# Three blocks of a fused two-layer kernel joined into one, with the weight splits and statistics of the second attention placed elsewhere

### What is the reference?

```python
# layer 0: x += tanh(g_xattn[0]) * mlstm(LN(x), ctx);  x += tanh(g_ffn[0]) * moe0(LN(x))
for i in range(2):                                   # two shared experts, every token
    shared += silu(xf @ sw1[i].T) * (xf @ sw3[i].T) @ sw2[i].T
rw, sel = top_k(xf @ router_w.T + expert_bias, 2);  rw = softmax(rw)
out = sum_e combine[:, e] * ffn_e(xf) + shared       # 8 routed experts, hidden 512
# layer 1: 16 heads of width 16, keys and values from ctx
q, k, v = heads(LN(x) @ Wq.T + bq), heads(ctx @ Wk.T + bk), heads(ctx @ Wv.T + bv)
x += tanh(g_xattn[1]) * softmax(q @ k.T / 4 + (mask - 1) * 10000) @ v
# then 16 small experts (4 chosen per token, in groups) and one shared expert of hidden 512
```

### What does the change do?

The shared experts, the tiles and the attention with its feed forward become one block: only semaphores order them. The scratch tiles of the last eight units of the shared experts move to another buffer, so that the rest of expert 1's weights is loaded beside those units. The first token tile is loaded once 28 of the 32 units are done. The loads of attention weights, keys and masks go from the second tile to the last one, and the memsets of the value tiles to the start of the tiles' stage. ACT waits for the stored results before it writes the keys of chunk 1. GpSimd splits blocks 0 and 1 in quarters, at slots 2 to 5 and 7 to 10. The statistics of chunks 2 and 3 are taken in slot 0, their scales in slot 1. Functions' new arguments (`block`, `sems`, `before`, `ones_ready`) are left out below where they are only handed on.

```diff
...
 LATE_COLS = 3 * HID
+LAST_FIRST_BLOCK = NSH0 * HT * NCH - HT
...
         oT_ready, back_ready, o_ready, added = sem("oT_ready"), sem("back_ready"), sem("o_ready"), sem("added")
-        block = ctx.enter_context(nc.Block())
         V_NTH = (1, 3, 2, 4)
...
         def _(pool):
-            for p in range(2):
-                pool.memset(v1[p][:], 0.0)
-            pool.drain()
-            for p in range(2):
-                pool.memset(v1[p][:, :, :, DH1:DH1 + 1], 1.0)
-            pool.drain().then_inc(ones_ready, 1)
...
             split(rw_raw[:], rw[:, 0].rearrange("p k e -> p (k e)"), rw[:, 1].rearrange("p k e -> p (k e)"))
-            pool.wait_ge(raw_loaded[0], 16)
-            split(raw[0][:], *blocks[0])
+            def quarter(b, n):
+                pool.wait_ge(raw_loaded[0], 16 * (b + 1))
+                cols = slice(n * WN // 4, (n + 1) * WN // 4)
+                whi, wlo = blocks[b]
+                pool.tensor_tensor(whi[:, cols], raw[0][:, cols], cst[:, C_ONE:C_ONE + 1].broadcast_to([128, WN // 4]), ALU.mult)
+                pool.drain()
+                last = pool.tensor_tensor(wlo[:, cols], raw[0][:, cols], whi[:, cols].bitcast(F32), ALU.subtract)
+                if n == 3:
+                    last.then_inc(split_done, 1)
             for s in range(B):
-                if s == 6:
-                    pool.wait_ge(raw_loaded[0], 32)
-                    split(raw[0][:], *blocks[1])
+                if 2 <= s < 6:
+                    quarter(0, s - 2)
+                elif 7 <= s < 11:
+                    quarter(1, s - 7)
                 pool.wait_ge(o_ready, s + 1)
...
+            for p in range(2):
+                act.wait_ge(y_stored[p], 16 * ((NT + 1 - p) // 2))
             for n in range(2):
...
             normalise2(1)
-            deviation2(2)
-            deviation2(3)
             for n in range(2):
...
                     keep_out(s - 1)
+                if s == 0:
+                    deviation2(2)
+                    deviation2(3)
             for u in range(NU):
...
             normalise2(0)
+            keep((0, "x", 1))
             for n in range(2):
                 keep((1, "v", n))
-            keep((0, "x", 1))
-            for c in range(1, NCH):
-                statistics2(c)
-                if c == 2:
-                    scale2(1)
-                    normalise2(1)
-            scale2(2)
-            scale2(3)
+            statistics2(1)
+            scale2(1)
+            normalise2(1)
             for s in range(B + 2):
...
                     keep_turned(s - 1, 1)
+                if s == 1:
+                    scale2(2)
+                    scale2(3)
                 if s in (1, CH + 1):
...
                     soft(s, 1)
+                if s == 0:
+                    statistics2(2)
+                    statistics2(3)
                 keep(early)
...
         sb = lambda n, s, d=F32: ctx.enter_context(nc.sbuf_tensor("f_" + n, s, d))
-        sem = lambda n: ctx.enter_context(nc.semaphore("f_" + n))
+        sem = lambda n: sems.enter_context(nc.semaphore("f_" + n))
         pb = lambda n: ctx.enter_context(nc.psum_tensor("f_" + n, [128, 512], F32))
...
+        with nc.sbuf_tensor("f_plain2", [128, 3 * 512], F32) as plain2:
+            pass
         xhi, xlo = sb("xhi", [128, KT, T], F32R), sb("xlo", [128, KT, T], F32R)
         hhi, hlo = two(sb, "hhi", [128, 512], F32R), two(sb, "hlo", [128, 512], F32R)
-        act_g, hid = [plain[0], plain[1]], [plain[2], sb("hid1", [128, 512])[:]]
+        hid1 = sb("hid1", [128, 512])[:]
+        plain2 = [plain2[:, 512 * n:512 * (n + 1)] for n in range(3)]
+        act_of = lambda u: (plain2 if u >= NU - U else plain)[u % 2]
+        hid_of = lambda u: hid1 if u % 2 else (plain2 if u >= NU - U else plain)[2]
         hrstd = sb("hrstd", [128, B])
...
         w_loaded = sem("w_loaded")
-        block = ctx.enter_context(nc.Block())
...
             sp.dma_start(W[:, 1, 0:LATE_COLS], w_dram[NSH0 + 1, :, 0:LATE_COLS]).then_inc(w_loaded, 16)
-            sp.wait_ge(w_loaded, 16 * E0)
+            sp.wait_ge(hlo_ready, NU - U)
+            sp.dma_start(W[:, 1, LATE_COLS:WN], w_dram[NSH0 + 1, :, LATE_COLS:WN]).then_inc(w_loaded, 16)
...
                 act.wait_ge(gu_ready, u + 1)
-                act.activation(act_g[u % 2], gate[u % 2][:], ACT.Silu).then_inc(silu_ready, 1)
+                act.activation(act_of(u), gate[u % 2][:], ACT.Silu).then_inc(silu_ready, 1)
...
                 wait(act, h_used, u - 1)
-                act.copy(hhi[u % 2][:], hid[u % 2]).then_inc(hhi_ready, 1)
+                act.copy(hhi[u % 2][:], hid_of(u)).then_inc(hhi_ready, 1)
...
                 dve.wait_ge(silu_ready, u + 1)
-                dve.tensor_tensor(hid[q], act_g[q], up[q][:], ALU.mult).then_inc(gu_free, 1)
+                dve.tensor_tensor(hid_of(u), act_of(u), up[q][:], ALU.mult).then_inc(gu_free, 1)
                 dve.drain().then_inc(hid_ready, 1)
...
                 dve.wait_ge(hhi_ready, u + 1)
-                dve.scalar_tensor_tensor(hlo[q][:], hid[q], 1.0, hhi[q][:].bitcast(F32), ALU.mult, ALU.subtract).then_inc(hlo_ready, 1)
+                dve.scalar_tensor_tensor(hlo[q][:], hid_of(u), 1.0, hhi[q][:].bitcast(F32), ALU.mult, ALU.subtract).then_inc(hlo_ready, 1)
...
                     experts_of_tiles()
-            for half in range(2):
-                add_half(NCH - 1, half)
...
-def routed_tiles(nc, W, w_dram, xg_dram, y_dram, tile_expert, cst, y_stored, later):
...
+        def add_last(dve):
+            for j in range(CH):
+                last = dve.scalar_tensor_tensor(X[:, (NCH - 1) * CH + j, :],
+                                                y_bank[(2 * NCH - 2 + j // 2) % 3][:, (j % 2) * D:(j % 2 + 1) * D],
+                                                tanh_col, X[:, (NCH - 1) * CH + j, :], ALU.mult, ALU.add)
+            last.then_inc(y_free, 2)
+        return add_last, w_loaded, choice_done, h_used, y_free
...
+def routed_tiles(nc, block, sems, W, xg_dram, y_dram, tile_expert, cst, y_stored, later, before):
...
+    add_last, w_loaded, choice_done, h_used, y_free = before
...
         sb = lambda n, s, d=F32: ctx.enter_context(nc.sbuf_tensor("t_" + n, s, d))
-        sem = lambda n: ctx.enter_context(nc.semaphore("t_" + n))
+        sem = lambda n: sems.enter_context(nc.semaphore("t_" + n))
         pb = lambda n: ctx.enter_context(nc.psum_tensor("t_" + n, [128, 512], F32))
...
         xT = two(sb, "xT", [128, KT, 128])
+        y = two(sb, "y", [128, D])
         act_g = two(sb, "act_g", [128, HID])
         hidT = two(sb, "hidT", [128, HT, 128])
-        y = two(sb, "y", [128, D])
         gate, up, y_ps = two(pb, "gate"), two(pb, "up"), two(pb, "y_ps")
         x_turned, h_turned = pb("x_turned"), pb("h_turned")
-        late_up, late_down = sem("late_up"), sem("late_down")
         x_loaded = two(sem, "x_loaded")
...
         dest_ready, sent = sem("dest_ready"), sem("sent")
-        block = ctx.enter_context(nc.Block())
...
                 sp.dma_start(x[p][:], xg_dram[ds(i * 128, 128), :]).then_inc(x_loaded[p], 16)
-                if isinstance(i, int) and i == 0:
-                    for cols, loaded in ((slice(LATE_COLS, DOWN_COLS), late_up), (slice(DOWN_COLS, WN), late_down)):
-                        sp.dma_start(W[:, 1, cols], w_dram[NSH0 + 1, :, cols]).then_inc(loaded, 16)
-                elif isinstance(i, int) and i == 1:
+                if isinstance(i, int) and i == NT - 1:
                     for dst, src, loaded in later:
...
+            sp.wait_ge(h_used, LAST_FIRST_BLOCK)
             over(sp, load)
...
                 if isinstance(i, int) and i == 0:
-                    pe.wait_ge(late_down, 16)
+                    pe.wait_ge(y_free, 2 * NCH)
                 pe.wait_ge(hidT_ready, i + 1)
...
             turn_x(0, 0, 1)
+            pe.wait_ge(choice_done, 1)
+            pe.wait_ge(w_loaded, 16 * (E0 + 1))
             e0 = expert(0)
             product(0, 0, gate, 0, gate_ready, e0)
-            pe.wait_ge(late_up, 16)
             product(0, 0, up, 1, up_ready, e0)
...
             keep_x(0, 0)
+            dve.wait_ge(h_used, NSH0 * HT * NCH)
+            add_last(dve)
             keep_x(1, 1)
...
                                         for n in ("y_stored", "k_loaded", "m_loaded"))
-        w_loaded = ctx.enter_context(nc.semaphore("p_w_loaded"))
+        w_loaded, ones_ready = (ctx.enter_context(nc.semaphore(n)) for n in ("p_w_loaded", "p_ones_ready"))
         later = [(t["w"][:], wqkv.rearrange("w p k n -> p w k n"), w_loaded), (t["bqk"][:], bqk, w_loaded),
...
                          raw1_loaded, dead)
-                shared_feed_forward(nc, X, XN, plain, W, w0, under_tokens, raw, raw1_loaded, [sw0, halves_of("sw1")], rw, eb, h, hstd, cst, home,
-                                    slots_blank, xg_dram, slots, slot_weight, tile_expert, g_tanh[:, 2:3])
```

(29 more changed lines are left out.)

### Where does the old version spend its time?

One profiled execution on the slowest core, in us unless ns is written; L12 is line 12 of the kernel. 1 busy time (PEld: TensorE's weight loads), 2 busy tenths in 40 slices (PEclk: granted clock), 3 DMA queues, 4 the chain that ended last, 5 costly groups with the idle time before them and its releaser, 6 DMA issues. The chain is left out here.

```text
span 947.6 us, 15076 instructions
## 1 busy us (share of the span) xinstructions
PE 806.8 (85%) x5110; PEld 587.4 (62%) x5111; DVE 509.9 (54%) x1161; ACT 379.5 (40%) x833; POOL 179.2 (19%) x160
## 2 busy tenths in 40 slices
PE   4467399998979999999999746989678899999997
PEld 3356377877855555555555424555456787888886
DVE  4568764642422222222222398788886666666644
ACT  5468454322311111111111337877863634344232
POOL 0086110066101111111111590033100000000000
PEclk9789699998989999999999887999988999999999
DMA  8448630042323111111110610200100404031040
GB/s 294 151 143 336 239 134 1 1 151 76 120 88 102 44 44 44 39 44 44 44 44 28 233 62 1 79 13 1 68 1 3 90 1 113 1 76 38 3 111 22
DMA packets 33721, 74.13 MB, mean 78 GB/s; under 512 B 4416, under 2 KB 20416, under 8 KB 32032
## 3 DMA queue, kind: packets, MB, share of 16 engines
q1 hardware_dynamic: 30256, 64.03, 21.4%
q0 software_dynamic: 3408, 9.34, 2.7%
HBM read 61.73 MB, written 16.78 MB: 83 GB/s over the span
## 5 line engine op out<-in xcount | busy, mean ns | idle before, releaser
L2141 ACT COPY t_hidT<-t_h_turned 128x512 f32<-128x512 f32 x39 | 22.8, 585 | 194.6 <-PE t_h_turned L2096 194.6
L1063 ACT ACTIVATE a_pr<-a_sc,a_nmx 128x128 f32<-128x128 f32 x256 | 78.0, 389 | 22.5 <-DVE a_nmx L1252 22.2
L2068 POOL DMA_INDIRECT outputs<-t_y,t_dest x39 | 37.4, 959 | 247.0 <-DVEq L2164 247.0
L2088 PE MATMUL t_gate<-W,t_xT 128*128 x156 | 75.6, 608 | 1.2 <-DVE t_xT L2149 1.2
L2149 DVE COPY t_xT<-t_x_turned 128x256 f32<-128x256 f32 x39 | 16.6, 425 | 108.0 <-PE t_x_turned L2078 108.0
L2107 PE MATMUL t_y_ps<-W,t_hidT 128*128 x312 | 73.9, 380 | 0.8 <-ACT t_hidT L2141 0.8
L2088 PE MATMUL t_up<-W,t_xT 128*128 x156 | 73.5, 593 | 0.0
L1114 ACT CAST a_hhi<-a_hid 128x512 fp32r<-128x512 f32 x48 | 29.8, 620 | 80.2 <-DVEq L1404 78.6
L2107 PEld LDWEIGHTS t_y_ps<-W,t_hidT 128*128 128x128 f32 x312 | 56.3, 190 | 7.5 <-issue 1.5
L1406 DVE TENSOR_TENSOR a_hlo<-a_hid,a_hhi 128x512 fp32r<-128x512 f32 x48 | 33.2, 692 | 35.2 <-ACT a_hhi L1114 35.2
L1103 ACT ACTIVATE a_act_g<-a_score 128x512 f32<-128x512 f32 x48 | 28.6, 597 | 54.0 <-PE a_score L933 53.8
(11 more groups left out here) (380 smaller groups left out, 2045.1 us busy)
## 6 DMA issues: line engine op xcount, KB each, us to landing
W<-in_w_dram SPq DMA_DIRECT2D x9, 1536.0 KB, 8.3
a_cb<-comb_rows SPq DMA_DIRECT2D x16, 512.0 KB, 7.9
W<-m_rows SPq DMA_DIRECT2D x14, 512.0 KB, 4.8
slot_tokens<-in_blank_rows_dram SPq DMA_DIRECT2D x1, 5031.0 KB, 22.2
t_x<-slot_tokens SPq DMA_DIRECT2D x39, 129.0 KB, 2.0
a_raw<-in_w_dram SPq DMA_DIRECT2D x3, 1536.0 KB, 7.4
a_picked<-outputs SPq DMA_DIRECT2D x8, 512.0 KB, 8.4
X<-in_x_dram SPq DMA_DIRECT2D x4, 512.0 KB, 6.2
```

The costliest lines, as they stand in the source:

```text
L1063: last = act.activation(pr[s % 2][:, g, i], sc[s % 2][:, g, i], ACT.Exp, bias=nmx[s % 2][:, g, i:i + 1])
L2068: pool.indirect_dma_start(y_dram, bass.IndirectOffsetOnAxis(ap=dest[p][:, 0:1].bitcast(U32), axis=0), y[p][:], None).then_inc(y_stored[p], 16)
L2088: last = pe.matmul(out[p][:], xT[p][:, k], W[:, ds(e, 1), at:at + HID], start=(k == 0), stop=(k == KT - 1))
```

### How long did it take before?

| | before |
|---|---|
| median of 3 runs | 941.32 us (941.3 to 942.97) |
| profiled execution, its own time | 949.43 us |
| span of the profiled execution | 947.6 us |
| mean granted TensorE clock | 0.947 of full |
| busy: PE, PEld | 806.8 us (85%), 587.4 us (62%) |
| busy: DVE, ACT, POOL | 509.9 us (54%), 379.5 us (40%), 179.2 us (19%) |
| stage of the tiles, window 262 to 524 us | PE busy 248.25 of 262 us, clock 0.99 |
| window 524 to 572 us | PE busy 27.17, DVE 33.62, ACT 15.10, POOL 36.07 of 48 us, clock 0.80 |
| window 572 to 605 us | PE busy 26.63, DVE 25.71, ACT 27.63 of 33 us, clock 0.83 |

### What happened to the run time?

The kernel now needs 2.5% less time.

| | before | changed |
|---|---|---|
| median | 941.36 us (941.3 to 942.97, 4 runs) | 918.51 us (917.02 to 920.03, 4 runs) |
| ratio, 95% interval | | 0.9745 (0.973 to 0.976) |
| profiled execution, its own time and span | 949.43, 947.6 us | 919.63, 917.8 us |
| mean granted TensorE clock | 0.947 | 0.955 |

What follows compares the result with a forecast made beforehand. The prediction saw engines standing still at both joints and, as the large term, a late softmax ahead of attention slot 0. 5 + 4 + 15 - 6 = 18 us less gave about 923 us; likeliest 924 us, range 915 to 933 us.

Steps and rivals of the forecast that it cites:

- the large term: Ahead of attention slot 0: without statistics, scales and splits there, the softmax could start 15.1 us earlier.
- the small terms: Gains of 5 us at the tiles' start and 4 us at their end, and 6 us that comes back.
- the results' read-back sets VectorE's addition to X: At the tiles' end: stored results must still be read back, so the addition moves by perhaps 4 us, not 6.
- splits beside the slots hold nothing: In attention's slots: softmax additions never took over 1225 ns, even beside block 1's split, so no such stall is expected.
- the terms simply add: Over the whole kernel: joints and attention summed as 5 + 4 + 15 - 6 = 18 us less.
- the two joints: Before and after the token tiles, TensorE waits 3.97 and 5.99 us; removing these waits was put at 5 and 4 us.
- The stall's removal: Ahead of slot 0's softmax: it could start at about 554.4 us instead of 569.50 us, 15.1 us earlier.
- The joint at the tiles' start: After the shared experts: first token tile loaded four units earlier, about 4 us, plus 1 us for a clock staying up.
- The joint at the tiles' end: After the last down product: key and value projections start at once; VectorE's addition to X moves perhaps 4 us.
- What comes back: In slots 0 and 1: about 5 us for statistics, scales and function-table changes, plus waiting on queued projections; together 6 us.

### Why was the prediction right, and where its steps missed?

The forecast was 924 us, range 915 to 933, from 5 + 4 + 15 - 6 = 18 us; measured were 918.51 us, 22.9 us less than before. Direction, range and the large term held. The sizes of the small terms missed, mostly on the low side, and three assumptions were wrong: that the results' read-back sets VectorE's addition to X, that splits beside the slots hold nothing, and that the terms simply add. That the sum came close is in part luck: the two joints gave 5.9 us more than forecast, while the stall gave 1.6 us less and the slots took back 2.9 us more.

**Main cause.** VectorE was held by GpSimd ahead of the second attention. Its path from the last tile's output to the first softmax fell from 47.1 to 26.7 us. At the heart is a hold: with VectorE's statistics and scales of chunks 2 and 3 ahead of the softmax and GpSimd's whole split beside them, two scale operations on 128x4 elements last 3.6 and 6.6 us, the second as long as the 6.65 us split. Rows of the kernel before, ahead of that second one:

```profile
556.93 1.39 DVE L1219 BATCH_NORM_STATS2 a_stats<-X 128x6 f32<-128x256 f32 x4
...
557.46 5.30 POOL L773 TENSOR_TENSOR a_block0hi<-a_raw,cst 128x3072 fp32r<-128x3072 f32 x1
...
559.16 3.62 DVE L1230 SCALAR_TENSOR_TENSOR a_shift<-a_mean_var,a_rstd 128x4 f32<-128x4 f32 x1
```

In the joined kernel, putting both back (whole splits, and statistics and scales ahead of the softmax) cost 15.0 of the 22.9 us (918.5 to 933.5), and one operation lasted 6.63 us again. Putting back only the whole splits cost 1.9 us, only the early statistics 3.8 us. The clock blurs these two, since their traces were spared a low clock in slot 15 that cost the changed kernel 3.6 us. Up to the start of slot 15 the prices are 4.5, 3.2 and, for both, 13.5 us. So each of the two edits removes most of the loss. The Trainium skill, SBUF — State Buffer, section Who interferes with whom, says that a VectorE operation with two SBUF inputs and a GpSimd operation that reads SBUF exclude each other, and that one outside the two-port modes with at most one SBUF input isn't touched; by that rule, the trace agrees: the scale operation has two SBUF inputs, while the statistics that run into the split kept 1.39 us for four.

**The stall's removal, put at 15 us.** Measured from the first addition to X to the softmax: 31.20 to 17.75 us, 13.45 us. Right in kind, a little high in size. The forecast let the softmax start as soon as the scores end. VectorE's normalisation of chunk 1 stays ahead of it, and it ends later: 2.83 us from 554.18 us before, 2.80 us from 528.35 us in the changed kernel, whose softmax starts at 531.07 us, right behind it.

**The joint at the tiles' start, put at 5 us.** The forecast took about 4 us of TensorE's wait for the first token tile and 1 us for the clock. Measured were 7.97 us. The first gate product came 4.45 us earlier (9.03 to 4.58 us after the last silu), and its matmuls took 1.98 in place of 3.77 us: the granted clock was 1.00 there, and 0.50 over 278.1 to 283.2 us before. Not foreseen: the third tile's load had stood behind the attention's loads. With those loads back at the second tile TensorE waited 3.08 us there (1.22 us before the change, none after), and the kernel took 924.9 us, 6.4 us more, of which 3.5 us lie at these tiles. With the first tile's load put back behind the last unit the kernel took 923.4 us, 4.9 us more: a pause of 2.23 us and a gate product of 3.45 us. The Trainium skill, TensorE: Matmul & The Clock Gate, section What's actually happening, says that after idling the array is clocked at 1.2 GHz and under load at 2.4 GHz; the trace agrees, these matmuls take nearly twice as long behind the pause.

**The joint at the tiles' end, put at 4 us.** 6.90 us at the first addition to X. The step assumed that the results' read-back set that addition. Before, VectorE came straight from the value copies, which moved with TensorE; the read-back became the limit only afterwards, with a wait of 1.21 us. The step also put nothing on the clock at this joint: the key projection took 3.60 us in place of 5.63.

**What comes back, put at 6 us.** 7.7 us up to the last softmax addition, 8.9 us with the stretch behind it. Slot 0 gave back 3.0 us, as statistics should. The assumption that splits beside the slots hold nothing came from additions that read PSUM. It failed for the normalisation of chunk 3, whose input and output are in SBUF: held beside a quarter, two of them took 1.92 us in place of 0.73, and slot 5 lost 1.15 us. The largest piece was not in the forecast: in slot 15 the granted clock was 0.52 over 10 us of matmuls, where before it was 1.00, which cost 3.6 us there. The 1.2 us behind slot 15 aren't explained by that fall: the kernel before with only the attention's part of the change had the same low slot 15 and took 229.70 us behind it, against 229.67 us before.

**Adding the terms.** The forecast added joints and attention as if independent. By the medians they are not. Joining the blocks, with splits and statistics left where they were, gained 8.8 us; the attention's part on the kernel before (quarters, later statistics and scales) gained 2.6 us (interval 1.4 to 6.1); both together 22.9 us. The traces locate most of the 11.5 us between. Joining alone brought the addition to X 6.7 us forward but the softmax only 3.1 us, because GpSimd's additions of chunks 1 to 3 waited 5.9 us for their rows and 3.35 us more after the first, and the split and the hold hung on them. The attention's part alone brought the softmax 9.4 us forward, with VectorE waiting 2.5 us for scores whose query projections ran at a clock of 0.61. Both together brought it 20.35 us, 7.8 us more than the sum. And the low clock of slot 15, 3.6 us, was in the traces of the joining alone, of the attention's part alone and of both together, and not in the one before, so it is paid once and not twice: 7.8 + 3.6 = 11.4 us. That this meets the 11.5 is in part luck. The attention's part alone ran in two groups, and its trace is of the slower one; the three faster runs (933.9 to 935.1 us) gained 7.6 to 8.8 us, and against them only 5 to 7 us are left between. That the parts interact is seen in the traces; how much is not settled.

**What stays open.** Why the clock falls inside slot 15 in some kernels and behind it in others: it stayed up there before, with whole splits and with early statistics (4.5 us for the slot's last part), and fell in the changed kernel, with the joining alone, with the attention's part alone and with the attention's loads at the second tile (8.2 us); with the first tile loaded late that part took 5.2 us. No run tells what decides it. Times of some kernels of this family lie in two groups (919.8 and 920.2 against 924.5 and 925.2 with the early statistics, 933.9 to 935.1 against 938.8 to 943.6 with the attention's part alone); that the clock makes them was not traced. Open too are 2.8 us of the 6.4 us with the attention's loads at the second tile, which that trace has lost before the edit takes effect.

### What carries over to other kernels?

A tiny VectorE operation with two inputs in SBUF can last as long as the GpSimd operation beside it (6.63 against 6.65 us here), and it counts as busy; read its duration against the neighbour's end, then move either one, for one move is often enough. Price a joint between stages by the landmark where it ends, not by the idle time of one engine, and look for which loads stood in the queue ahead of the first useful one. Test the halves of a compound change apart before adding their gains: here medians of 8.8 and 2.6 us made 22.9. Look at every run of a half, too: where they fall in two groups the median says little.

### What did the runs show of the hardware?

- A hold ends with GpSimd's instruction to within 0.02 us: 549.91 against 549.90 us with whole splits, 548.15 against 548.14 us with both parts as before. The same operation without a neighbour takes 0.16 us.
- GpSimd's split wasn't slowed by it: 6.65 us while VectorE was held, 6.72 us for block 1's low split before the change, where nothing was held.
- In the joined kernels GpSimd stands still for 3.35 us after its first addition to X, to the hundredth the same in six traces; before, no such gap. What it waits for isn't shown.
- In the changed kernel TensorE's query projection of chunk 0 waits 2.44 us for value copies that it doesn't read: VectorE now copies the turned rows ahead of them, but the count on which TensorE waits still has them first. Behind that wait the projections of chunk 0 took 3.20 and 2.37 us, where before they took 1.96 and 1.88 us.
